# Retention's project stage: k's three stores issued by GpSimd, values' bias added where the attention output is placed

**Profiler page.** The page is one execution under the profiler, slowest core; times in us unless marked ns, Lnnn a source line. Parts: engine busy times, 40 slices in busy tenths (PEclk is TensorE's granted clock), DMA queues, the critical chain, the costliest instruction groups (busy, mean ns, idle before and its releaser), DMA issues. The chain is left out here.

```text
span 3475.9 us, 51677 instructions
## 1 busy us (share of the span) xinstructions
PE 3028.7 (87%) x17140; PEld 2012.0 (58%) x17140; DVE 2465.7 (71%) x5884; ACT 1749.7 (50%) x3844; POOL 1375.7 (40%) x1366
## 2 busy tenths in 40 slices
PE   6999974999883899999659998889799999999989
PEld 2555554888741344444548887679545555555557
DVE  4888876777565777776757775313499999999964
ACT  2444421433352699998323333235366666666644
POOL 3444431222233577777202223422144444444432
PEclk9999976999996899999669998569899999999999
DMA  3000012111032110100221000000000000000001
GB/s 114 1 1 1 1 31 77 38 38 36 1 113 90 35 31 26 30 27 15 88 68 49 28 28 27 1 1 1 1 1 1 1 1 1 1 1 1 1 13 37
DMA packets 106567, 91.43 MB, mean 26 GB/s; under 512 B 15373, under 2 KB 96147, under 8 KB 104000
## 3 DMA queue, kind: packets, MB, share of 16 engines
q1 hardware_dynamic: 104928, 87.31, 8.0%
q10 hardware_dynamic: 1376, 0.82, 0.1%
HBM read 57.66 MB, written 30.15 MB: 25 GB/s over the span
## 5 line engine op out<-in xcount | busy, mean ns | idle before, releaser
L2428 ACT ACTIVATE m_x_hT<-m_x_hid,wm_b 128x260 f32<-128x260 f32 x512 | 244.2, 477 | 414.7 <-PE m_x_hid L2367 414.7
L1319 POOL TENSOR_TENSOR c_tE<-c_tE,c_tDm 128x256 f32<-128x256 f32 x512 | 372.2, 728 | 139.5 <-ACT c_tE L1279 125.8
L1202 DVE TENSOR_REDUCE c_tM<-c_tpa 128x2 f32<-128x512 f32 x512 | 330.1, 682 | 130.9 <-PE c_tpa L1104 129.9
L1279 ACT ACTIVATE c_tE<-c_tpb 128x512 f32<-128x512 f32 x512 | 309.7, 606 | 43.3 <-PE c_tpb L1121 43.3
L2367 PE MATMUL m_x_hid<-m_x_xg,wm_w 128*128 128x260 f32 x1024 | 315.2, 390 | 1.4 <-DVE m_x_cols L2311 1.2
L2375 PE MATMUL m_x_yp<-m_x_hT,wm_w 128*128 128x260 f32 x1024 | 310.2, 386 | 0.0
L1655 POOL TENSOR_TENSOR b_wkv<-b_at,b_rec 128x512 f32<-128x512 f32 x128 | 163.1, 1275 | 306.2 <-DVE b_rec L1591 306.2
L1104 PE MATMUL c_tpa<-c_tK,c_Qm 96*128 96x256 f16 x1024 | 205.0, 283 | 48.5 <-DMA c_Qm<-aug_d 35.4
L1260 ACT ACTIVATE c_tDm<-wc_pos,c_LD 128x128 f32<-128x128 f32 x512 | 209.2, 411 | 19.6 <-PEq L96 19.6
L1121 PE MATMUL c_tpb<-c_Qm,c_tK 101*128 101x256 f16 x1024 | 198.3, 275 | 23.5 <-ACT c_tE L1279 23.3
L2375 PEld LDWEIGHTS m_x_yp<-m_x_hT,wm_w 128*128 128x128 f32 x1024 | 197.0, 192 | 31.0
(11 more groups left out here) (349 smaller groups left out, 7693.3 us busy)
## 6 DMA issues: line engine op xcount, KB each, us to landing
m_x_ir<-idx_d SPq DMA_DIRECT2D x16, 1040.0 KB, 7.2
xn_d<-xn SPq DMA_DIRECT2D x32, 256.0 KB, 2.3
m_x_xs<-xn_d SPq DMA_DIRECT2D x16, 512.0 KB, 4.1
c_tK<-k_d SPq DMA_DIRECT2D x32, 192.0 KB
c_Qm<-q_d SPq DMA_DIRECT2D x128, 48.0 KB
wm_w<-in_m_w SPq DMA_DIRECT2D x2, 2048.0 KB, 10.5
gate_d<-c_pgate SPq DMA_DIRECT2D x16, 256.0 KB
q_d<-c_phi SPq DMA_DIRECT2D x32, 128.0 KB
```

The lines of the kernel that those rows point to most:

```text
L1202: nc.vector.tensor_reduce(out=M[:, u % 2, 2 * h:2 * h + 2], in_=pa[:, h % 2], axis=AX.X, op=ALU.max).then_inc(s["max_done"], 1)
L1279: nc.scalar.activation(E[:, h % 8].rearrange("p a q -> p (a q)"), pb[:, h % 2, :], ACT.Exp).then_inc(s["exp_done"], 1)
L1319: nc.gpsimd.tensor_tensor(diag, diag, Dm[:, u % 2, h:h + 1, :].to_broadcast([P, 2, P]), ALU.mult).then_inc(s["dmul_done"], 1)
L2428: nc.scalar.activation(hT[:, e % 2, j, :], hid[:, c % 2, 0:QW], ACT.Gelu, bias=w["m_b1"][:, c:c + 1]).then_inc(s["gelu_done"], 1)
```

**Timings so far.**

- median of 3 runs: 3485.37 us
- profiled execution: 3477.65 us, its span 3475.9 us
- mean granted TensorE clock: 0.916
- project, from the first cs to the start of the last group's cs: 951.63 to 1080.05 us
- busy over the whole span: PE 3028.7, DVE 2465.7, ACT 1749.7, POOL 1375.7 us

**Task.**

```python
def _L0_attn_b_ref(x, wq, bq, wk, bk, wv, bv, wg, bg, wo, bo, wd, bd, gamma, beta):
    Q, K, V = (proj(wq, bq), proj(wk, bk), proj(wv, bv))   # 16 heads of 8, proj(w, b) = x @ w.T + b
    Q, K = (rope(Q), rope(K))
    scores = einsum('bhqd,bhkd->bhqk', Q, K) / scale + pos_diff * log_decay
    attn = softmax(scores, axis=-1)
    out = einsum('bhqk,bhkd->bhqd', attn, V)
    on = normalise_per_head(out) * gamma + beta             # moments over the tokens and the head
    gate = silu(x @ wg.T + bg)
    return gate * on @ wo.T + bo
```

**Patch.** GpSimd issues the three stores of k, one group late, after the sums of the next group; they count on two semaphores of their own, and what overwrites hi or lo waits for both sets. SyncE keeps the stores of gate and q. ScalarE copies the values from PSUM to VO without the bias, in place of VectorE's addition; the bias is added, one number per partition, when the transposed attention output is placed.

```diff
-        OUTS = 16 * 7
+        OUTS, K_OUTS = 16 * 4, 16 * 3
             def work(g, slot, i):
-                dve.wait_ge(s["v_done"], g + 1)
-                nc.vector.tensor_tensor(VO[:, bass.ds(g * GT, GT), :], vp[:].rearrange("p (a d) -> p a d", a=GT),
-                                        w["c_bv"][:, None, :].to_broadcast([P, GT, D]), ALU.add).then_inc(s["v_out"], 1)
                 dve.wait_ge(s["th_done"], g + 1)
                 at_least(dve, out_sem[slot], OUTS * i)
                 nc.vector.scalar_tensor_tensor(out=gate[:, slot, :], in0=th[:], scalar=1.0, in1=gateb[:], op0=ALU.add,
                                                op1=ALU.mult).then_inc(s["gate_done"], 1)
+                at_least(dve, k_out[slot], K_OUTS * i)
...
         @block.gpsimd
         def _(pool):
+            def store(g, slot):
+                at = bass.ds(g * GW, GW)
+                pool.wait_ge(s["lo_done"], 2 * g + 2)
+                for term, ks in enumerate((hi, hi, lo)):
+                    rows = slice(term * HD, (term + 1) * HD)
+                    nc.gpsimd.dma_start(scr["k"][:, rows, :, at].rearrange("r d g t -> r (d g) t"), ks[:, slot, 1, :]).then_inc(k_out[slot], 16)
+
             for g in range(NG):
                 for j in range(2):
                     pool.wait_ge(s["cs_done"], 4 * g + 2 * j + 2)
                     at_least(pool, s["lo_done"], 2 * g - 1 + j)
                     nc.gpsimd.tensor_tensor(rot[:, j, :], cs[:, 2 * j, :], cs[:, 2 * j + 1, :], ALU.add).then_inc(s["rot_done"], 1)
+                if g > 0:
+                    store(g - 1, (g - 1) % 2)
+            store(NG - 1, (NG - 1) % 2)
+            for q in k_out:
+                pool.wait_ge(q, K_OUTS * NG // 2)
...
+            def values(g):
+                act.wait_ge(s["v_done"], g + 1)
+                nc.scalar.copy(VO[:, g * GT:(g + 1) * GT, :], vp[:].rearrange("p (a d) -> p a d", a=GT)).then_inc(s["v_out"], 1)
+
             def split(g, slot, i):
                 at_least(act, out_sem[slot], OUTS * i)
+                at_least(act, k_out[slot], K_OUTS * i)
...
                 gates(g)
+                values(g)
                 split(g, g % 2, g // 2)
...
-                for term, (qs, ks) in enumerate(((hi, hi), (lo, hi), (hi, lo))):
+                for term, qs in enumerate((hi, lo, hi)):
                     rows = slice(term * HD, (term + 1) * HD)
                     nc.sync.dma_start(scr["q"][:, rows, :, at].rearrange("r d g t -> r (d g) t"), qs[:, slot, 0, :]).then_inc(out_sem[slot], 16)
-                    nc.sync.dma_start(scr["k"][:, rows, :, at].rearrange("r d g t -> r (d g) t"), ks[:, slot, 1, :]).then_inc(out_sem[slot], 16)
...
             def place(b):
...
-                nc.scalar.copy(VO[:, bass.ds(b * 2, 2), :], misc[:, 1:3, :]).then_inc(s["vo_done"], 1)
+                nc.scalar.activation(VO[:, bass.ds(b * 2, 2), :], misc[:, 1:3, :], ACT.Identity, bias=w["c_bv"][:, 0:1]).then_inc(s["vo_done"], 1)
```

More of the change, by code:

```diff
@@ L817, in retention_project @@
         out_sem = (s["out0"], s["out1"])
+        k_out = scr["k_out"]
         ps = lambda name, shape: ctx.enter_context(nc.psum_tensor(tag + name, shape, F32))
@@ L2788, in lay_out @@
         o["c_" + n] = c(a["L0_attn_b_" + n].T)
-    for n in ("bv", "bo"):
-        o["c_" + n] = c(np.broadcast_to(a["L0_attn_b_" + n], (P, D)))
-    for n in ("bg", "gamma", "beta"):
+    o["c_bo"] = c(np.broadcast_to(a["L0_attn_b_bo"], (P, D)))
+    for n in ("bv", "bg", "gamma", "beta"):
         o["c_" + n] = col(a["L0_attn_b_" + n])
@@ L2825, in hybrid_program @@
         scr = retention_scratch(nc)
+        stores = sems(nc, top, "st_", "k_out0 k_out1")
+        scr["k_out"] = (stores["k_out0"], stores["k_out1"])
         arrived = sems(nc, top, "in_", "x m c r b")
```

**Effect.** New time over old: 0.9961, so close to no change.

The changed kernel takes 3473.40 us, the median of 11 runs (3464.34 to 3478.40); the kernel before took 3485.35 us in the 11 runs beside it. The ratio is 0.9961, with a 95% interval of 0.9950 to 0.9972: faster by 12 us, where 32 were forecast.

What follows compares the result with a forecast made beforehand. The prediction took SyncE's full store queue to bound the project stage; 34 us from shorter groups plus a shorter drain, less GpSimd's end costs, were counted as 32 us, giving 3453 us, range 3442 to 3476 in 8 cases of 10.

Steps and rivals of the forecast that it cites:

- The step that failed: Project stage: SyncE, left four stores of seven, needs 4/7 x 9.01 = 5.1 us a group and stops setting the pace.
- The way to the other side: Project stage: GpSimd at 2.6 us a store makes groups 10.3 us, the kernel about 3503 us; chance of slower 0.14.
- GpSimd's share: Project stage: two sums and three stores, at an estimated 1.29 us a store, take GpSimd 6.4 us a group.
- The bias: Placing of the attention output: adding values' bias there is one activation for another and costs nothing.
- The sum: Project stage: groups fall from about 9.0 to 6.4 us, some 13 of 16 gain 2.6 us, 34 us; counted 32 us.
- The end of the stage: Last group of the project stage: stores drain in about 4 us instead of 9, less GpSimd's last stores, completion and semaphores.

**Why the prediction was wrong.**

The direction was right and the range, 3442 to 3476 us, held 3473.40; the size was not: 12 us gained of the 32 forecast.

- **The step that failed.** The prediction saw rightly that the stores set the pace, seven of them in 9.01 us, and that ScalarE and VectorE waited for them 65.8 and 43.0 us. It then gave the four stores left to SyncE 4/7 of the 9.01 us, 5.1 us a group "at the present rate", and concluded that SyncE stops setting the pace. It did not ask what set that rate. The stores of q and k are addressed in HBM as 4 x 32 x 512 and ran on about four of the sixteen DMA engines: while they ran alone, the sixteen were busy 0.27 on average, at 97 GB/s. Moving three of them to GpSimd gives them another issuer and leaves each transfer as narrow, and SyncE's own stores did not keep their rate beside them: the three stores of q in a group, 4.1 us at 97 GB/s, took 4.9 to 8.2 us in the changed kernel, 5.9 in the median, and ScalarE still waited 36.7 us for a store, now GpSimd's.
- **The number that shows the cause.** With all seven stores left on SyncE and only the rows changed, so that each store's 128 partitions go to 128 consecutive rows, the kernel before took 3432.67 us instead of 3485.38 us, and a group 6.33 us instead of 9.01 us. A store then held SyncE for 0.45 us. The changed kernel with these rows took 3445.40 us, also with groups of 6.33 us and with no wait for a store. (Both put q's and k's features in other places, so they compute another attention and serve to show the cost alone.) The narrow transfers, and not the issuing engine, are the main cause of both the old pace and the small gain.
- **What the change did gain.** The group fell to 7.79 us on average instead of the 6.4 forecast, which over 15 intervals leaves 11.6 us of saving in the traces of the two kernels. While both queues ran, they moved more than one alone: 163 GB/s in 1 us without gate's store, against 97. But then SyncE's 1 KB packets began at half their rate, 23 to 26 in 0.5 us instead of 47, as they would if the two queues met on some of the engines, and for 3 us after GpSimd's packets had ended still at 17 to 35; what slows that stretch is open. The Trainium skill, "DMA: Bandwidth & Descriptors", section "Issuing engines are not separate DMA queues", says that DMAs from several issuers run on the same sixteen engines and that a second issuer saves only sequencer time. With 128 rows the change brought no gain (3445.40 against 3432.67 us), which agrees; with the old, narrow stores the 163 against 97 GB/s is more than that, and there the measurement decides.
- **Stores and bias apart.** The three stores moved alone gave 3476.70 us, a ratio of 0.9985 (0.9968 to 1.0002), and the bias alone 0.9990 (0.9973 to 1.0007): neither can be told from no change, and only the two together can (0.9961). How the 12 us divide between them is not shown.
- **A rival that fell.** It is not the late landing of GpSimd's stores (6.8 us after issue) that sets the new pace. With four slots for k the kernel took 3472.81 us and waited 55.1 us on ScalarE for the stores of q instead; with GpSimd's stores issued ahead of its sums it took 3477.43 us. In both the last of GpSimd's stores then landed later still, 10.6 and 8.6 us after issue.
- **The way to the other side.** The prediction feared a slower kernel if GpSimd needed over 2.2 us for a store, or if its sums and VectorE's instructions held each other up as much. A store took 0.70 us; the sum went from 1.27 to 1.41 us, and with four slots for k it was back at 1.28 us at the same total.
- **GpSimd's share.** Forecast at 6.4 us a group with an estimated 1.29 us for a store; a store took 0.70 us and GpSimd was busy 4.9 us a group. The error was on the safe side and changed nothing, as GpSimd's own work did not set the pace.
- **The bias.** "One activation for another" that "costs nothing" was wrong: it was an activation in place of a copy, and placing the output took 0.486 us instead of 0.383 us, 32 times 0.103 = 3.3 us, and attend grew by 3.4 us. In the project stage of the kernel before it freed nothing: moved alone it gave 3483.78 us, a ratio of 0.9990 (0.9973 to 1.0007), and VectorE waited longer for the same stores.
- **The sum.** 34 us in the groups and some 5 at the end, less a part of that for GpSimd's last stores, were counted as 32 us; no number was given for what takes the sum down. Most groups of the kernel before were also a little shorter than the 9.0 us used, 8.80 to 8.88 us from one sum over xT to the next, which is 2 to 3 us over 13 groups. The 6.3 to 6.4 us that the other engines need were right: 6.33 us with 128 rows.
- **The end of the stage.** Forecast some 5 us shorter, less GpSimd's part; from the last group's cs to attend's first copy it went from 53.1 to 50.8 us.

One reading of the kernel before would have shown it: its first stores of q and k held SyncE for 0.5 to 0.7 us, and from the second group on most of them for 1.1 to 1.9 us. An issue that grows while nothing about the store changes was here a wait for room in the queue, and the share of 0.27 says how many engines made the room.

**What to carry to other kernels.**

When stores follow each other without a gap, ask first whether the issuer or the transfer is slow: compare an issue at the start, on an empty queue, with one of the steady state, and read the DMA share and GB/s in windows of 1 us. A share that stood at a constant 0.27 while the queue was full went with transfers on about four of sixteen engines; then the address pattern is the thing to change (here to 128 rows on both sides, worth 53 us), and another issuer (12 us, with the bias) or more slots (nothing beyond that) bring little. And a transfer time measured on one queue is not to be carried over to two without a row for it. Before an addition is moved from an engine that waits to one that is in step with the rest, price the new place by itself: 0.1 us in each of 32 steps was over a quarter of the net gain here.

**What the runs showed of the hardware that was not expected.**

- A store of 128 rows of 1 KB moved at 97 GB/s on a mean of 4.3 engines when addressed as 4 x 32 x 512, and the same bytes at 266 to 270 GB/s when addressed as 128 x 512, with shares of 0.81 to 0.83.
- Two queues on such transfers did not add up: q's three stores of a group took 5.9 us (median) beside GpSimd's of k, and 8.6 us with four slots for k, instead of 4.1 us, and the changed kernel took 3473 to 3477 us whatever the slots or the order of issue.
- Instructions of VectorE and GpSimd that ran side by side took longer: gate's on VectorE, 0.68 us elsewhere, took 1.38 us beside GpSimd's sum in the kernel before with 128 rows, and in the changed kernel with these rows lo's two took 2.23 us instead of 1.28 and the two sums 2.95 us instead of 2.58. No run took this apart.
- ScalarE's activation with a bias per partition took 0.486 us for 128 x 256 out of PSUM, its copy 0.383 us.
